# Triangular inverse by Gauss steps on level matrices side by side, each level's pairs in one run, whole projections between levels

## The diff under test

The inverse of each 32-token block is computed by elimination. The off-diagonal matrices of all five levels are transposed, scaled and kept side by side in `LL`; `Tc`, the growing result, takes the last of its five places. For each level, one product (`eliminate`) of that level's block-diagonal matrix with the levels still to come, side by side, replaces `merge_a` and `merge_b`: the product is up to 128 columns wide and is subtracted in place (`take_products`). A level is worked in two halves of eight cells, each in two of four PSUM banks. The pairs of all five levels, the diagonal and the near pairs now stand ahead of the first elimination; two gate projections and the turned values moved in between the pairs, and one projection of the next group follows each of the first four eliminations. `merge_a`, `merge_b`, `spread_b`, `take_a` and `take_b` are gone. GpSimd's scaling of 2048 columns is cut into four instructions of 512. The joins to 64 and 128 tokens and the chunk stage stay as they are.

```diff
         Bc = [sb(f"Bc{l}", [P, CELLS, NEAR]) for l in range(SMALL)]
-        Bd = [sb(f"Bd{j}", [P, CELLS, P]) for j in range(2)]
+        Qd = sb("Qd", [P, CELLS, P])
+        LL = sb("LL", [P, SMALL, CELLS, NEAR])
         Aqc = sb("Aqc", [P, CELLS, NEAR])
-        Tc = sb("Tc", [P, CELLS, NEAR])
+        Tc = LL[:, SMALL - 1, :, :]
...
@@ -627,6 +645,12 @@
                                              pv[:, :, 0, s - 1:s].broadcast_to([P, nb, s]), ALU.mult))
             nc.gpsimd.sem_inc(lev_ready, 1)
 
+            def by_head(out, a, b):
+                for h in range(SLOTS):
+                    v = slice(h * T, (h + 1) * T)
+                    last = nc.gpsimd.tensor_tensor(out[:, v], a[:, v], b[:, v], ALU.mult)
+                return last
+
             def scale(k, grp):
                 d = dec[:, k % 2, :]
                 pool.wait_ge(dec_loaded[k % 2], loads_of(grp, k))
@@ -637,14 +661,14 @@
                         pool.wait_ge(*DU.full(("o", grp - 1, TPB - 1)))
                     elif grp:
                         pool.wait_ge(*QU.full(("far", grp - 1, SLOTS - 1)))
-                    nc.gpsimd.tensor_tensor(KQ[k % 2][:, 0, :], KT[:, :], d, ALU.mult).then_inc(scaled, 1)
...
+                    by_head(d, KT[:, :], d).then_inc(scaled, 1)
 
             def norms(which, grp):
...
@@ -768,25 +792,18 @@
                     v = chunk_of(gate[:, :, :], b)
                     nc.scalar.activation(v, v, ACT.Silu).then_inc(gate_done, 1)
 
-                def spread_b(l):
-                    k = SMALL * grp + l
-                    act.wait_ge(b_ready, k + 1)
-                    if k >= 2:
-                        act.wait_ge(*YU.full(("a", *divmod(k - 2, SMALL))))
+                def spread_q(l, h):
+                    act.wait_ge(Q_turned, 2 * (SMALL * grp + l) + h + 1)
                     for j in range(NEARS):
-                        last = nc.scalar.activation(Bd[k % 2][near(j), :, near(j)], Bc[l][near(j), :, :], ACT.Copy)
-                    last.then_inc(Bd_spread, 1)
-
-                def spread_r(l):
-                    s = 1 << l
-                    act.wait_ge(R_ready, SMALL * grp + l + 1)
-                    if grp and l == 0:
+                        last = nc.scalar.activation(Qd[near(j), eight(h), near(j)], Rc[near(j), eight(h), :], ACT.Copy)
+                    last.then_inc(Q_spread, 1)
+
...
@@ -816,36 +833,29 @@
                         take_y(grp - 1, TPB - 1)
                 for b in range(TPB):
                     silu_gates(b)
-                spread_b(0)
-                spread_b(1)
-                for l in range(SMALL - 1):
-                    spread_r(l)
-                    if more and l >= 2:
-                        if l == 2:
-                            act.wait_ge(w_loaded, 48 * (grp + 2))
-                        tap(l - 2, grp + 1)
-                    if l + 2 < SMALL:
-                        spread_b(l + 2)
-                    if more and l > 2:
-                        silu(l - 3, grp + 1)
+                for h in range(2):
+                    spread_q(0, h)
                 take_near(0)
                 take_near(1)
-                if more:
-                    tap(SMALL - 3, grp + 1)
-                    silu(SMALL - 4, grp + 1)
-                act.wait_ge(pairs_ready, SMALL * (grp + 1))
+                for l in range(1, SMALL):
+                    spread_q(l, 0)
+                    if more:
+                        if l == 1:
+                            act.wait_ge(w_loaded, 48 * (grp + 2))
+                        tap(l - 1, grp + 1)
+                    spread_q(l, 1)
+                    if more and l > 1:
+                        silu(l - 2, grp + 1)
+                act.wait_ge(diag_ready, grp + 2)
                 for j in range(NEARS):
                     last = nc.scalar.activation(Aqk[near(j), :, near(j)], Aqc[near(j), :, :], ACT.Copy)
                 last.then_inc(aqk_spread, 1)
                 take_far(0)
...
@@ -996,20 +1012,22 @@
                                       QT[:, tokens(t, j)])
                     last.then_inc(Q_written, 1)
 
-                def pairs(l):
+                def pairs(l, b):
 
                     x = ("pairs", grp, l)
                     s = 1 << l
-                    pe.wait_ge(scaled, NL * grp + l + 1)
-                    pe.wait_ge(q_scaled, LEVELS * grp + l + 1)
-                    pe.wait_ge(*QU.free(x))
-                    for t in range(CELLS):
+                    if b == 0:
+                        pe.wait_ge(scaled, NL * grp + l + 1)
+                        pe.wait_ge(q_scaled, LEVELS * grp + l + 1)
+                        pe.wait_ge(*QU.free(x))
+                    for t in range(TPB * b, TPB * (b + 1)):
                         for j in range(NEARS):
                             out = QU.tile(x)[near(j), t * NEAR:(t + 1) * NEAR]
                             kq = KQ[l % 2][:, :, tokens(t, j)]
                             last = mm(out.rearrange("p (w n s) -> p w n s", w=2, s=s), kq[:, 0, :],
                                       kq.rearrange("p w (n two s) -> p w n two s", two=2, s=s)[:, :, :, 1, :])
-                    last.then_inc(Q_written, 1)
+                    if b == SLOTS - 1:
+                        last.then_inc(Q_written, 1)
 
...
@@ -1039,34 +1057,31 @@
                                   KQ[0][:, :, of + HALF:of + P])
                     last.then_inc(Q_written, 1)
 
-                def merge_a(l):
-
-                    x = ("a", grp, l)
-                    pe.wait_ge(Bd_spread, SMALL * grp + l + 1)
+                def eliminate(l, h):
+
+                    pe.wait_ge(Q_spread, 2 * (SMALL * grp + l) + h + 1)
                     if l:
-                        pe.wait_ge(T_ready, SMALL * grp + l)
-                    pe.wait_ge(*YU.free(x))
-                    for t in range(CELLS):
-                        for j in range(NEARS):
-                            last = mm(bankY[near(j), t * NEAR:(t + 1) * NEAR], Bd[(SMALL * grp + l) % 2][:, t, near(j)],
-                                      Tc[:, t, :] if l else near_eye[:, :])
-                    last.then_inc(Y_written, 1)
-
-                def merge_b(l):
-
-                    pe.wait_ge(y_ready, (SMALL + 1) * grp + l + 1)
-                    pe.wait_ge(R_spread, SMALL * grp + l)
-                    pe.wait_ge(*DU.free(("t", grp, l)))
-                    for t in range(CELLS):
-                        for j in range(NEARS):
-                            last = mm(bankD[near(j), t * NEAR:(t + 1) * NEAR], R[:, t, near(j)], Ysb[:, t, :])
-                    last.then_inc(D_written, 1)
+                        pe.wait_ge(p_taken, 4 * (SMALL * grp + l - 1) + 2 * (h + 1))
+                    else:
+                        pe.wait_ge(pairs_taken, SMALL * (grp + 1))
+                    levels = slice(l, SMALL) if l else slice(0, SMALL - 1)
+                    wide = NEAR * (levels.stop - levels.start)
+                    for q in range(2):
+                        x, units = ("p", grp, l, h, q), product_units(h)[q]
+                        pe.wait_ge(*units.free(x))
+                        for i in range(TPB):
+                            t = EIGHT * h + TPB * q + i
+                            for j in range(NEARS):
+                                out = units.tile(x)[near(j), i * wide:(i + 1) * wide]
+                                last = mm(out.rearrange("p (w n) -> p w n", n=NEAR), Qd[:, t, near(j)],
+                                          LL[:, levels, t, :])
+                        last.then_inc(units.written, 1)
 
                 def join_a():
 
...
-                gates(2)
                 norm(2)
                 if grp:
                     y_out(grp - 1, TPB - 1)
                 norm(3)
-                gates(3)
-                norm(4)
-                norm(5)
+                for m in range(SLOTS, 2 * SLOTS):
+                    norm(m)
+                for l in range(SMALL):
+                    for b in range(SLOTS):
+                        pairs(l, b)
+                    if l < 2:
+                        gates(2 + l, 0)
+                        gates(2 + l, 1)
+                    elif l < SLOTS:
+                        turn_values(2 * (l - 2))
+                        turn_values(2 * (l - 2) + 1)
                 diagonal()
-                pairs(0)
-                norm(6)
-                norm(7)
-                pairs(1)
+                near_pairs(0)
+                near_pairs(1)
+                if more:
+                    pe.wait_ge(w_loaded, 48 * (grp + 2))
                 for l in range(SMALL):
-                    merge_a(l)
-                    if l < 2:
-                        turn_values(2 * l)
-                        turn_values(2 * l + 1)
-                    elif more:
-                        if l == 2:
-                            pe.wait_ge(w_loaded, 48 * (grp + 2))
-                        project(l - 2, grp + 1)
-                    if l:
```

(162 more changed lines are left out.)

71 lines of the change are left out of this document (29 added, 42 removed).

## The computation

```python
def step(S, inp):
    qt, kt, vt, gt, bt = inp
    S = S * jnp.exp(gt)[..., None]
    err = jnp.einsum('bhk,bhkv->bhv', kt, S)
    delta = bt[..., None] * (vt - err)
    S = S + kt[..., None] * delta[:, :, None, :]
    ot = jnp.einsum('bhk,bhkv->bhv', qt, S)
    return (S, ot)
```

## Where the time went without the edit

| what | value |
|---|---|
| time, median of 3 runs | 1138.69 us (1130.99 to 1138.89) |
| profiled execution: its time | 1128.73 us |
| profiled execution: span of the slowest core (core 3) | 1126.9 us |
| cores, spans | 1112.5 to 1126.9 us |
| TensorE matmuls, busy | 911.4 us, 81% of the span, 12602 instructions |
| VectorE busy | 527.2 us, 47% |
| ScalarE busy | 469.1 us, 42% |
| GpSimd busy | 325.4 us, 29% |
| inverse stage of group 1, 216 to 300 us: granted TensorE clock | 0.76 |
| chunk stage of group 1, 300 to 355 us: granted TensorE clock | 0.97 |

### Its profile

The page is one execution under the profiler, slowest core; times in us unless marked ns, Lnnn a source line. Parts: engine busy times, 40 slices in busy tenths (PEclk is TensorE's granted clock), DMA queues, the critical chain, the costliest instruction groups (busy, mean ns, idle before and its releaser), DMA issues. The chain is left out here.

```text
span 1126.9 us, 29286 instructions; the slowest of 8 cores (1112.5 to 1126.9 us)
## 1 busy us (share of the span) xinstructions
PE 911.4 (81%) x12602; PEld 638.3 (57%) x12602; DVE 527.2 (47%) x1095; ACT 469.1 (42%) x1203; POOL 325.4 (29%) x191
## 2 busy tenths in 40 slices
PE   5675689856897558995567799984999899998998
PEld 3244477544775536764467556552556466666665
DVE  5854328554385434475322323246885333335333
ACT  2555365453654536455353321121885343333111
POOL 0547242563425634056343100016530000000000
PEclk9786789967999667897568989996999999999999
DMA  4264212432124321204220131403560004000341
GB/s 118 84 191 140 92 32 69 137 122 84 32 76 125 131 77 40 75 1 139 74 77 1 28 113 57 128 1 112 141 198 2 0 17 140 1 0 20 100 120 49
DMA packets 56080, 88.63 MB, mean 79 GB/s; under 512 B 6320, under 2 KB 25104, under 8 KB 55952
## 3 DMA queue, kind: packets, MB, share of 16 engines
q1 hardware_dynamic: 55680, 86.50, 24.5%
q10 hardware_dynamic: 272, 0.26, 0.1%
HBM read 82.56 MB, written 4.19 MB: 77 GB/s over the span
## 5 line engine op out<-in xcount | busy, mean ns | idle before, releaser
L640 POOL TENSOR_TENSOR KQ<-KT,dec 128x2048 f32<-128x2048 f32 x28 | 131.3, 4690 | 100.7 <-PE bankQ L907 62.5
L907 PE MATMUL bankP<-XT,W 128*128 128x512 f32 x192 | 109.0, 697 | 20.1 <-DVE VT L1262 11.2
L907 PE MATMUL bankQ<-KQ 128*32 128x32 f32 (+2 forms) x2944 | 68.5, 230 | 47.7 <-issue 46.9
L907 PEld LDWEIGHTS bankQ<-KQ 128*32 128x32 f32 (+1 forms) x2944 | 61.0, 139 | 53.1 <-issue 51.3
L789 ACT ACTIVATE R<-Rc 32x256 f32<-32x256 f32 (+1 forms) x80 | 36.8, 460 | 101.4 <-DVE Rc L1391 100.6
L1713 PE MATMUL e_bank_d<-e_dn,e_hT 128*128 128x256 f32 (+1 forms) x288 | 77.1, 398 | 0.0
L907 PEld LDWEIGHTS bankP<-XT,W 128*128 128x128 f32 x192 | 37.8, 218 | 60.9 <-issue 28.8
L1752 ACT ACTIVATE e_sg<-e_bank_g 128x512 f32<-128x512 f32 (+1 forms) x36 | 17.6, 490 | 121.8 <-PE e_bank_g L1699 121.8
L1764 DVE TENSOR_TENSOR e_hT<-e_sg,e_bank_u 128x512 f32<-128x512 f32 (+2 forms) x54 | 27.2, 508 | 82.7 <-PE e_bank_u L1699 69.0
L1713 PEld LDWEIGHTS e_bank_d<-e_dn,e_hT 128*128 128x128 f32 (+1 forms) x288 | 50.0, 188 | 26.1 <-issue 21.6
L907 PE MATMUL bankY<-Tc,Bd 128*32 128x32 f32 x2048 | 30.9, 225 | 38.3 <-issue 38.3
(11 more groups left out here) (305 smaller groups left out, 2038.0 us busy)
## 6 DMA issues: line engine op xcount, KB each, us to landing
dec<-decay SPq DMA_DIRECT2D x144, 256.0 KB
e_gu<-in_L_ffn_gate_up SPq DMA_DIRECT2D x18, 368.0 KB, 3.0
e_gu<-in_L_ffn_gate_up SPq DMA_DIRECT2D x9, 512.0 KB, 4.6
e_dn<-in_L_ffn_down SPq DMA_DIRECT2D x36, 128.0 KB, 3.4
l_W<-in_L_ffn_kv_wT SPq DMA_DIRECT2D x8, 512.0 KB, 10.1
decay<-KQ SPq DMA_DIRECT2D x9, 256.0 KB, 2.1
W<-in_L_attn_Wv SPq DMA_DIRECT2D x4, 512.0 KB, 4.8
W<-in_L_attn_Wk SPq DMA_DIRECT2D x4, 512.0 KB, 6.5
```

What stands on the lines that cost most here:

```text
L640: nc.gpsimd.tensor_tensor(KQ[k % 2][:, 0, :], KT[:, :], d, ALU.mult).then_inc(scaled, 1)
L907: return nc.tensor.matmul(out, lhsT, rhs, start=first, stop=last)
```

## Measured

Slower: a run takes 2.0% more time than it did.

The kernel took 1158.81 us (median of 4 runs, 1148.09 to 1203.98) against 1134.84 us before (median of 4). The ratio is 1.0198, 95% interval 1.0112 to 1.0284: about 2% slower.

The account below looks back on a forecast made before the run. TensorE's runs of tiny matmuls, stalled on "issue", were taken to set the pace. New stages of 75 us against 72, with 4 us back, left groups 0 to 2 even; the last saved 6: 1138.7 - 6 = 1132.7 us, range 1102 to 1165.

Parts of the forecast that it names:

- so some 40 us: Pair stage: five levels and near pairs before the first elimination, about 6 us a step for GpSimd scaling plus decay load.
- first three groups come out about even: Groups 0 to 2: 75 us against the old stage's 72 us, with 4 us back from projections moved into gaps.
- the central case: Whole kernel: groups 0 to 2 about even, the last some 6 us shorter, 1138.7 - 6 = 1132.7 us.
- the forecast's case for a slower kernel: Late gate weights ahead of decay: 5 us a group, wide products 3 more; about 1165 us; slower by over 1%: 0.30.
- 7 us a level, 35 us for five: Eliminations: products, subtraction, transpose and spread for each half, beside a projection and a convolution, estimated at this time.
- The floor of 17 us a group: Old merges: four of nine runs per group go, at about 4.2 us a run, so 17 us could be saved.
- Most of it is handed back: Groups' stages: most of the 17 us saving returns through wider products, level steps and pairs no longer hidden behind merges.
- what the moved projections give back: Each group: 4 us come back as two gate projections and one value projection move into gaps.
- The slower case's second term: Eliminations: wide products at the low clock add 3 us a group, in the case reaching about 1165 us.

## Looking back

### Why the prediction was wrong

The forecast was 1132 us, a small gain, with a range of 1102 to 1165 us. The kernel took 1158.81 us, 2% slower: the time lies inside the range, on the side that the forecast did not call and gave a chance of 0.30.

**The main cause.** The changed kernel computes gate projections 2 and 3 between the pairs. In the order in which the DMA-issuing engine works through its loads, a wait for all four gates and then the next group's 0.75 MB of gate weights stand ahead of the decay of the fourth pair level (k = 3, decay 3). So in group 1 this decay is issued at 242.82 us, after 12.7 us of standing still, and GpSimd waits 12.11 us for it where it waited 2.03 us before. With wait and load both moved behind the decays, and nothing else touched, the kernel took 1119.61 us, 1.4% faster than the kernel before; with the wait alone left in place it took 1143.35 us. Of the 39 us that wait and load cost ahead of the decays, 24 are lateness and 15 are bytes, by the medians; the intervals leave the 15 anywhere from 2 to 24 us. With the two gate projections put back ahead of the pairs, and wait and load left in place, the kernel took 1132.42 us and the wait for this decay was 2.02 us. The Trainium skill, page "DMA: Bandwidth & Descriptors", section "Issuing engines are not separate DMA queues", says that DMAs from any engine run on the same 16 DMA engines. No run here issued these loads from another engine. Issued from there, the load would no longer hold up the decays behind it, but by that sentence its bytes would still share the DMA engines with theirs.

**The step that failed.** The forecast put the pair stage (all pairs done ahead of the first elimination) at about 6 us a step, "so some 40 us", in every group, and so had the first three groups come out about even. Measured were 59.2, 52.8 and 55.6 us in the three groups that load gate weights, and 41.5 us in the last, which does not. The 40 us were a sum of scalings and decay loads alone; what else stood in the same program order was left out of the central case. It was named only in the forecast's case for a slower kernel, as a slip of 5 us a group. Moving the wait and the load away shortened the pair stages of the three groups by 11.7, 12.1 and 13.2 us (slowest core of each profile). The trace shows waits for decay 3 of 12.24, 12.11 and 14.52 us in the three groups, where the kernel before had 2.03 us in group 1. Whoever names a dependence in the adverse case must follow it through the order of the loads: in group 1 of the changed kernel the last gate addition starts at 241.14 us, the gate weights are issued at 241.84 us, and decay 3 has landed by 254.37 us. That the addition now stands behind two levels of pairs, and the load behind the addition, could be read from the change.

**The elimination was over-priced.** The forecast had 7 us a level, 35 us for five, and feared the low clock. From the first elimination to the join, 28.9 to 29.6 us were measured with projections between and 22.4 us without. The same count of 128-column products that the forecast put at some 3.5 us at full clock took 3.8 us in the second level (290.84 to 295.20 us, less a wait of 0.53 us). In group 1 the granted clock of that stretch was 0.96, against 0.60 in the pair stage ahead of it (windows of the changed kernel):

```profile
230.80:283.60 52.80, 22.22 (x857) 18.07 (x856) 24.35 (x34) 8.09 (x27) 34.31 (x28) 0.60 0.39 127
283.60:311.40 27.80, 22.96 (x659) 16.13 (x657) 20.20 (x52) 18.42 (x43) 16.87 (x15) 0.96 0.15 51
```

The columns after the stretch and its length are the busy times of TensorE's matmuls, its weight loads, VectorE, ScalarE and GpSimd, then clock, DMA share and GB/s. TensorE worked 22 us of 53 in the pair stage and 23 of 28 in the eliminations.

**The stalls of the old stage were seen, but not what they were worth.** The forecast said that runs of tiny matmuls stand in their middle for "issue", that is, with nothing that the profile shows to wait for, and that four of nine merge runs would go. In the kernel before, TensorE's "issue" idle time was 46.9 us at the pairs, 38.3 us at the first half of the merges, 14.5 us at the second and 2.0 us at the diagonal, 101.7 us in all. After the change 11.8 us remain at the pairs, 10.4 us at the diagonal and 0.5 us at the wide products. The floor of 17 us a group that the forecast drew from them, 4.2 us for each run that goes, was 12.5 us between the ends of two levels divided by three runs; that stretch also holds a projection of 1.98 us, and near pairs in place of a level's pairs. So the floor was set high, and no run isolated it.

The Trainium skill, page "Runtime: NRT & Kernel Launch", section "Instruction fetch mechanics", says that instructions arrive in 16 KiB blocks of 256, mostly hidden. The timeline before agrees with the block: between the pause that ends at 268.38 us and the next, which ends at 274.74 us, stand 128 matmuls (117 and 7 small ones and 4 of a projection), which with their weight loads are 256 instructions. The profiles' DMA tables list an instruction queue, before and after:

```profile
q8 instruction: 100, 1.64, 0.7%
```

```profile
q8 instruction: 84, 1.38, 0.5%
```

These are packets, MB and share. The 12602 matmuls and as many weight loads before would fill 98 blocks of 256, the 21094 instructions after would fill 82. The trace does not agree with "mostly hidden", for in group 1 the pauses were 0.2 to 3.9 us each. That the fetch is their cause was not isolated by a run.

**"Most of it is handed back" held once the load was out of the way.** The forecast said that what the matmul runs save would mostly go to the pairs, which no longer hide behind merges. With wait and load moved behind the decays the four groups took 284.0 us from first pairs to join, against 289.2 us before (means over the eight cores of each profile). The pair stages that now stand open took 40.7 to 47.5 us each on that kernel's slowest core, near the forecast's 40. The last group, which the forecast had some 6 us shorter, averaged 64.9 us in the changed kernel against 70.7 us before.

The cores of the kernel with wait and load moved spanned 12.1 us less than before on average (1109.2 against 1121.3 us): 5.2 us of it lie in the groups' stages and 5.8 us between the chunk stages' start and the next pairs, where two gate projections are gone. The forecast had put what the moved projections give back at 4 us a group; measured were about 2 us, the 5.8 us over three groups.

**The slower case's second term, wide products at the low clock, came only in part.** The forecast had 3 us a group for it. In group 1 the first two rows of the first elimination took 1.94 and 1.24 us where the same products took 1.06 to 1.08 us in the second, about 1 us lost. The granted clock was 0.50, the lower level of 1.2 GHz, from 283.6 to 285.3 us and 1.00, the upper one of 2.4 GHz, from 286.4 us on. Nor did it matter that GpSimd's scaling is cut in four: with the scaling in one instruction again, the kernel took 1163.35 us, ratio 1.0213 against 1.0198.

### What to carry to other kernels

When work is moved later on one engine, look at every engine that waits for its semaphore, the DMA-issuing one first: a load held back there held back all loads written behind it, wanted or not, here by 12.7 us. A prefetch for the next stage belongs behind the loads of this one unless its own condition comes early: with the condition early, in the kernel before, the same move gained nothing (ratio 1.0052, 0.9998 to 1.0106). And a serial stage that was hidden, once exposed, must be priced with everything that shares its queue, group by group; a last group that lacks one of the loads is an experiment already in the trace.

### What the runs showed of the hardware

- The DMA engines stood nearly idle while the load was late. From about 236.3 us, when decay 2 had landed, to 241.84 us they moved one packet of 16 KB, an instruction packet. The 0.75 MB of gate weights and decay 3 (1 MB) then took 12.5 us, from the first issue to the start of the scaling.
- The granted clock was low in the pair stage and high right behind it: in group 1, 0.60 over the changed kernel's pair stage and 0.63 with the load moved, then 0.96 and 0.93 in the eliminations. Both use 128x32 weight tiles, so the tiles alone did not bring the clock down; TensorE was busy for 22 us of 53 in the first and 23 us of 28 in the second stretch of the changed kernel. The eliminations' products are also wider, which no run told apart.
- Cores of one execution differed more than before: 1122.5 us on core 2 and 1157.5 us on core 0. On core 2 the wait for decay 3 in group 1 was 8.49 us, on core 0 12.11 us. The issuing engine stood about as long on both (12.4 and 12.7 us), but from its issue to the start of its scaling this decay took 9.2 us on core 2 and 11.5 us on core 0. Why one core's loads land sooner was not tried.
- GpSimd's scaling in four pieces took some 5.0 us alone, 5.9 to 6.0 us beside VectorE's work, and 6.93 us at one place ahead of the pairs; in one piece it took 4.5 us and 5.5 to 5.6 us. VectorE's subtraction from the identity, 3.92 us in group 1 before, took 0.65 us after, where no scaling ran beside it.
